# Sending the first block's rows after the attention's last addition

**Profiler page.** The page is one execution under the profiler, slowest core; times in us unless marked ns, Lnnn a source line. Parts: engine busy times, 40 slices in busy tenths (PEclk is TensorE's granted clock), DMA queues, the critical chain, the costliest instruction groups (busy, mean ns, idle before and its releaser), DMA issues.

```text
span 946.9 us, 15575 instructions
## 1 busy us (share of the span) xinstructions
PE 839.1 (89%) x4432; PEld 632.0 (67%) x4432; DVE 543.9 (57%) x1290; ACT 376.2 (40%) x757; POOL 472.2 (50%) x508
## 2 busy tenths in 40 slices
PE   5878798999899999999997997588889999999940
PEld 3667586888678877887883564377767777777630
DVE  5489659555864575456546667537444444444438
ACT  4133454455454554544445554233212333333310
POOL 2176446565666456555644653767733333343320
PEclk9999899999999999999999999859999999999975
DMA  9100122332223222323312110139633333333338
GB/s 316 78 1 2 33 84 84 91 92 84 85 84 99 84 84 84 100 84 100 89 56 78 25 22 16 55 134 408 239 115 88 95 104 105 95 96 107 90 117 333
DMA packets 67725, 97.95 MB, mean 103 GB/s; under 512 B 28858, under 2 KB 46398, under 8 KB 67520
## 3 DMA queue, kind: packets, MB, share of 16 engines
q1 hardware_dynamic: 60784, 79.18, 27.4%
q0 software_dynamic: 6864, 17.84, 5.0%
HBM read 74.54 MB, written 24.40 MB: 104 GB/s over the span
## 4 chain that ended last, share of the span: by engine, by line
PE 65%; DVE 15%; POOL 8%; issue 5%; DMA 3%; ACT 3%; SPq 1%; POOLq 0%; DVEq 0%; ACTq 0%
PE psum L1203 11%; PE psum L1204 10%; PE psum L1205 10%; PE psum L1568 9%; PE psum L1587 6%; POOL region L544 6%; PE psum L1420 3%; PE psum L1447 2%; PE psum L1560 2%; PE psum L1577 2%; DVE work L1016 2%; DVE h_lo L1029 2%; PE psum L1197 1%; DVE work L1019 1%; DMA parts<-w_raw,meta 1%
## 5 line engine op out<-in xcount | busy, mean ns | idle before, releaser
L493 POOL TENSOR_TENSOR w_lo<-w_raw,w_hi 128x512 fp32r<-128x512 f32 x88 | 115.6, 1313 | 139.9 <-ACT w_hi L621 139.8
L1203 PE MATMUL psum<-x_hi,w_hi 128*128 128x512 f32 x376 | 151.7, 403 | 0.2 <-POOL w_lo L493 0.2
L1205 PE MATMUL psum<-x_hi,w_lo 128*128 128x512 f32 x376 | 148.8, 396 | 0.0
L1204 PE MATMUL psum<-x_lo,w_hi 128*128 128x512 f32 x376 | 148.7, 395 | 0.0
L574 POOL DMA_INDIRECT parts<-w_raw,meta x79 | 77.7, 984 | 137.5 <-DMA meta<-region 106.1
L1016 DVE TENSOR_TENSOR work<-work,weights 128x512 f32<-128x512 f32 x88 | 74.7, 849 | 91.4 <-ACT work L670 91.4
L1568 PE MATMUL psum<-arena,w_raw 128*128 x316 | 108.4, 466 | 2.9 <-issue 2.7
L677 ACT CAST h_hi<-work 128x512 fp32r<-128x512 f32 x88 | 54.6, 621 | 138.4 <-DVE work L1019 138.4
L500 POOL TENSOR_TENSOR w_lo<-w_raw,w_hi 128x256 fp32r<-128x256 f32 x88 | 88.2, 1002 | 32.8 <-ACT w_hi L672 32.7
L1029 DVE TENSOR_TENSOR h_lo<-work,h_hi 128x512 fp32r<-128x512 f32 x88 | 70.3, 798 | 38.5 <-ACT h_hi L677 36.2
L1205 PEld LDWEIGHTS psum<-x_hi,w_lo 128*128 128x128 f32 x376 | 70.7, 188 | 17.2
(11 more groups left out here) (248 smaller groups left out, 1536.4 us busy)
## 6 DMA issues: line engine op xcount, KB each, us to landing
w_raw<-in_w SPq DMA_DIRECT2D x91, 384.0 KB, 3.0
w_raw<-region SPq DMA_DIRECT2D x79, 128.0 KB
arena<-in_wexp SPq DMA_DIRECT2D x16, 608.0 KB
arena<-parts SPq DMA_DIRECT2D x16, 512.0 KB, 9.7
region<-xn SPq DMA_DIRECT2D x17, 144.0 KB, 1.8
x<-in_x SPq DMA_DIRECT2D x4, 512.0 KB, 7.5
arena<-in_ctxT SPq DMA_DIRECT2D x4, 512.0 KB, 8.2
arena<-in_ctxV SPq DMA_DIRECT2D x1, 2048.0 KB, 10.8
```

The lines of the kernel that those rows point to most:

```text
L493: pool.tensor_tensor(w_lo[:, q, up], w_raw[:, r, up], w_hi[:, q, up], ALU.subtract) \
L1203: pe.matmul(out, a[0], b[0], start=start, stop=False)
L1204: pe.matmul(out, a[0], b[1], start=False, stop=False)
L1205: return pe.matmul(out, a[1], b[0], start=False, stop=stop)
```

**Starting point.**

| what | value |
|---|---|
| median of 3 runs | 949.72 us (947.34 to 954.64) |
| the profiled execution | 948.69 us, span 946.9 us |
| PE (TensorE) busy | 839.1 us, 89% of the span |
| DVE (VectorE) busy | 543.9 us, 57% |
| POOL (GpSimd) busy | 472.2 us, 50% |
| ACT (ScalarE) busy | 376.2 us, 40% |
| share of the chain that ended last | PE 65%, DVE 15%, POOL 8%, issue 5% |
| of it, POOL at the row sends (L544) | 6% |

**Task.**

```python
x = x + _L0_xattn_ref(_layernorm(x), ctx_2048, ctx_2048, ...)   # retention
x = x + _L0_ffn_ref(_layernorm(x), ...)                         # first mixture, dense over 16 experts
x = x + _L1_xattn_ref(_layernorm(x), ctx_2048, ctx_2048)        # attention, 16 heads of 16
x = x + _L1_ffn_ref(_layernorm(x), ...)                         # second mixture
...
# second mixture: each token goes to its best 4 of 16 experts
cw = _combine_weights(xt, gate_w)
for e in range(E):
    a = _swiglu(xt @ expert_up_w[e].T)
    out = out + cw[:, e:e + 1] * (a @ expert_down_w[e].T)
out = out + _swiglu(xt @ shared_up_w.T) @ shared_down_w.T
```

**Modification.** The sends of block 0 stood in the loop over the tiles, eight after the score shift of tile 14 and eight after that of tile 15. They now stand behind the loop, the last two additions, the last norm scale and the last split of a weight slab, in front of the sends of the other blocks. Their number and order stay the same.

```diff
                 if t in (3, 4):
                     split_slab(t - 3)
-                if t >= NT - 2:
-                    send_rows(0, 2 * (t - NT + 2), 2 * (t - NT + 2) + 2)
             for t in range(NT - 2, NT):
                 add_attention(t)
             norm_scale(3, NBLK - 1)
             split_slab(2)
-            for j in range(1, NBLK):
+            for j in range(NBLK):
                 send_rows(j, 0, TPB)
```

**Effect.** Slower: a run takes 1.5% more time than it did.

The changed kernel took 965.01 us (median of 4 runs, 962.85 to 965.69), the kernel before beside it 948.98 us. The ratio is 1.0146, 95% interval 1.0109 to 1.0183: slower, by 16 us between the medians and by 10 to 17 us by the interval. Measured once more, the changed kernel took 964.28 us against 951.62 us, ratio 1.0149 (1.0123 to 1.0176).

What follows compares the result with a forecast made beforehand. GpSimd was taken to bound the kernel where the change acts. Sends cost 20.6 us, attention gains 13 us, so the last send ends 7.6 us later; 949.7 + 7.6 + 3 for half clock gives about 960 us, range 951 to 968.

Steps and rivals of the forecast that it cites:

- 16 sends at 1.287 us, 20.6 us: On GpSimd, the sends moved from inside the attention into the string the gathered tiles wait for would cost 20.6 us.
- at least 8.3 us of waiting goes: Tile 15's maximum stood at 605.14 us but GpSimd, sending, reached its shift at 613.43; at least 8.3 us would go.
- another 4.7 us back: TensorE, idle at 610 to 614 us, stayed at half clock until about 637 us; without the gap, 4.7 us return.
- through the last score shifts: The trace's chain of waits was said to run through the last score shifts, then 48 row sends back to back.
- its 3 us: TensorE idles some 20 us after the shared expert, so gathered tiles begin at half clock, costing 3 us more.
- some 6 us: At the start of the gathered tiles, dense work should lift TensorE's half clock in some 6 us.
- the 22 us that it names as its source: The time between 614 and 637 us, which held much idle time, from which the clock's rise was estimated.

**Why the prediction was right, and which of its terms was wrong.**

The forecast was 960 us, slower by over 1% as the likeliest case, range 951 to 968. The changed kernel took 965.0 us, 1.5% over the kernel before, and 964.3 us when measured again. The reason given was the right one: more sends in the string than the drain gives back. That the time fell into the range although the gain was sized twice too large is owed to the width of the range: the forecast lies 5 us low, and 6.4 us of gain were missing.

**The main cause of the slowdown is that 16 row sends joined the string that the gathered tiles wait for.** GpSimd issues these indirect transfers one by one, 1.3 us each, and the transposes of the second gathered tile, right ahead of the first expert product, follow the last of them after 8.4 to 8.5 us in every kernel traced. With all 16 moved the last send was issued 113.7 us after tile 14's score shift, where it had been issued after 99.0 us: 14.7 us later. A kernel that keeps everything else of the change but puts 12 of the 16 sends where GpSimd idles, around the attention's last two additions, issues its last send after 98.6 us and took 947.3 us, against 949.1 us for the kernel before. So the same early norm scale and shift, without the longer string, cost nothing. TensorE's wait for the gathered rows shrank along, from 21 to 6 us, but filling it with idle products in the changed kernel left the last send where it was and took off only 3.1 us.

**The cost was forecast right.** The forecast had 16 sends at 1.287 us, 20.6 us. Going from 48 to 64 sends lengthened the string from 60.5 to 81.8 us, 21.3 us.

**The gain was sized twice too large.** The terms that failed are "at least 8.3 us of waiting goes" and "another 4.7 us back" from the clock, 13 us in all: the drain of the attention gained 6.6 us. The 8.3 us were the time by which tile 15's shift could start earlier, read as if that shift ordered what follows. It did start 8.2 us earlier (6.5 us after tile 14's shift, not 14.7), but the old chain of waits does not pass through it, as the prediction has it ("through the last score shifts"): it passes through the norm scale for block 2 to the row half on which TensorE's product of tile 14 with the values waits. The norm scale came 10.3 us earlier, and then VectorE was next: it spent 3.0 us on the softmax and group choice of block 1's routing ahead of that row half, and TensorE stood 4.25 us there. The product came 6.6 us earlier. In the kernel before, the small steps were hidden under the wait for GpSimd. With them put behind the row half the product came 9.3 us earlier than in the kernel before, and the last addition 3.07 us earlier than in the changed kernel (23.48 us after tile 14's shift, not 26.55). They are about half of the 6.4 us that were missing.

**The clock did not come back.** The forecast took it that full clock would hold once the stall was gone. From tile 14's product to the last addition the drain took 15.51 us before and after, so the 4.7 us measured nothing. The granted clock read 0.54 in the 4 us from 614 us and was at half until about 634 us, and tile 15's product with the values took 3.23 us as before, against 1.80 us for tile 13's at full clock. With VectorE's steps moved the clock held through tile 14's product and read 0.55 to 0.50 from 612 us on. TensorE had stood 2.64 us for the next part of the routing just ahead of that. That the waits left in the drain keep the clock down is argued from this and not shown, as no run took them all out. The Trainium skill ("TensorE: Matmul & The Clock Gate", Part 1) gives 1.2 GHz as the clock of an idle array and 2.4 GHz as that of a busy one; the trace agrees, with 3.23 and 1.80 us for products of one shape at granted clocks of 0.5 and 1.0, a ratio of 1.8.

**Not all of the sixteen held the drain up.** The forecast treated them as one block. Moving only the eight behind tile 15's shift left the last addition at 33.16 us after tile 14's shift, unchanged, and made the last send 10.2 us later (958.8 us). Moving only the eight behind tile 14's shift, which stood ahead of the norm scale for block 2 and tile 15's shift, gained the whole 6.6 us, and the last send was still 3.6 us later than in the kernel before (953.9 us against 949.1 us). GpSimd had 4.98 us of idle before the last addition in the old trace, which already said that the later eight cost nothing.

**The gap of TensorE was a small term, and its 3 us are not shown.** TensorE stood 21 us between the shared expert and the gathered tiles, and these began at half clock, as forecast. The forecast let the clock rise after some 6 us, which does not follow from the 22 us that it names as its source, but is what the trace has: the first gathered transposes start at 723.9 us, and the granted clock reads 0.50 up to 730 us and 0.90 in 730 to 732 us. The net price was less than 3 us, as far as the traces show. From the second tile's transposes to the twelfth's it is 25.5 us in the kernel before, at full clock, and 26.2 and 25.7 us in two traces of the changed kernel: 0.2 to 0.7 us more. TensorE stood still more often among the first of these tiles in the kernel before, which hides a part of what the half clock costs. With the gap filled by idle products the kernel took 961.15 us beside 964.28 us, 3.1 us less, but the clock fell at the start of the gathered tiles all the same and they started no faster. What the 3.1 us are stays open.

**What the sum then leaves.** 14.7 us at the string's end stand against 16.0 and 12.7 us between medians, which agree within their intervals. The single traces show less: from tile 14's shift to the end of the span it is 348.2 us in the kernel before and 360.0 and 359.9 us in two traces of the changed kernel, 11.8 us more. The gathered tiles took 2.5 us less after the change (200.4 us against 202.9 us from the second tile's transposes to the last tile's products), and TensorE's waits for gathered rows and for issue in that stretch fell from about 3.0 to 0.7 us. Whether that is the change's doing or differs between executions stays open; the stretch took 202.9 us with only the eight behind tile 14's shift moved, 199.6 us with only the other eight moved, and 200.0 us with twelve sends in GpSimd's idle time.

**What to carry to other kernels.**

Some work is done by an engine at a fixed price per piece, and a later stage waits for all of it. Such work belongs in that engine's idle time. Moving it out of the middle of a pipeline pays only for the pieces that hold somebody up, while each piece costs its full price at the end. Read for every piece who waits behind it: here eight of sixteen sends held nothing up. And size a removed wait along the chain that passes through it, up to the next thing in line: here VectorE had done its small steps under the old wait, and they became the next limit.

**What the runs showed of the hardware that was not expected.**

The granted clock fell although TensorE was kept busy until about 2 us before the first gathered tile. After 84 products in a row, at 1.00, two waits of 2.35 and 1.79 us with two small transposes between them were followed by a stretch that reads 0.81 and one at 0.50. In another execution the products lasted right up to the first gathered tile, and the clock still fell, to 0.57 in 720 to 724 us, behind a wait of 1.33 us and one of 0.53 us. Such filling did not hold the clock here.

Kernels that are alike for their first 600 us stood up to 7.0 us apart at tile 14's shift (597.81 and 604.81). In the pair compared most, 2.9 us of 5.1 were there by 27 us, after the load of `x`, and 1.6 us came from a stretch at 516 to 520 us where one trace reads a clock of 0.65 and the other 1.00. Two traces are best read from a common event just ahead of the change: from there the last addition agreed to 0.01 us (26.55 and 26.56) between two executions of the changed kernel.

Sends cost GpSimd nearly the same beside the load of the expert weights, which kept the DMA engines full (a share of 1.01 to 1.04 from 636 to 664 us): the first 24 of the string, up to 667.40 us, took 1.32 us each, and the 39 behind them 1.28 us.
